# Second attention: all Q/K projections first, two of them inside the preceding front, V projections woven with the maxima

**Trace summary.** How to read it: one execution, slowest core, us unless ns; L and a number is a source line. 1 busy time by engine, 2 the same in 40 slices (tenths; PEclk the granted TensorE clock), 3 DMA queues, 4 the chain that set the end, 5 groups by cost and what they waited for, 6 DMA issues and landing times.

```text
span 1370.4 us, 26531 instructions
## 1 busy us (share of the span) xinstructions
PE 1185.6 (87%) x9782; PEld 486.0 (35%) x9782; DVE 866.3 (63%) x2491; ACT 350.0 (26%) x723; POOL 123.5 (9%) x151
## 2 busy tenths in 40 slices
PE   6799756999999994688789999999759889999982
PEld 3477422333333331333334444433323323333320
DVE  4731476767787763654888888841358657777753
ACT  4434420000000000121166666674100000000000
POOL 1100010111111100220100000000100111111100
PEclk9899887999999997799999999999869999999995
DMA  9000332047503244239514331005640533514545
GB/s 368 11 1 1 142 137 99 32 175 280 216 33 128 94 155 170 94 101 128 101 42 78 58 56 29 2 2 215 279 167 17 224 123 138 185 65 140 179 179 206
DMA packets 44521, 166.15 MB, mean 121 GB/s; under 512 B 7613, under 2 KB 14355, under 8 KB 40039
## 3 DMA queue, kind: packets, MB, share of 16 engines
q1 hardware_dynamic: 34415, 137.28, 30.3%
q0 software_dynamic: 5760, 18.88, 4.0%
q10 hardware_dynamic: 4216, 8.29, 2.7%
HBM read 786.00 MB, written 22.03 MB: 590 GB/s over the span
## 4 chain that ended last, share of the span: by engine, by line
PE 75%; DVE 12%; DMA 5%; issue 3%; ACT 3%; SPq 1%; POOL 1%; ACTq 0%; POOLq 0%; DVEq 0%
PE PS L954 28%; PE PS L972 13%; PE PS L1397 5%; PE PS L1360 4%; PE PS L1384 4%; DVE PS L1519 3%; PE PS L975 2%; PE PS L706 2%; PE PS L689 2%; PE PS L1424 2%; PE PS L1343 2%; PE PS L479 2%; PE PS L493 1%; DMA HH<-in_w 1%; PE PS L1348 1%
## 5 line engine op out<-in xcount | busy, mean ns | idle before, releaser
L954 PE MATMUL PS<-arena 128*32 128x400 f32 x3456 | 399.0, 504 | 8.0 <-DMA HH<-in_w 4.0
L954 PE MATMUL PS<-HH,arena 128*32 128x400 f32 x1152 | 398.5, 504 | 0.0
L1119 DVE STREAM_TRANSPOSE arena<-arena 32x128 f32<-32x128 f32 x544 | 164.7, 303 | 144.8 <-DMA arena<-h_scratch,RT 137.6
L954 PEld LDWEIGHTS PS<-arena 128*32 128x32 f32 x3456 | 141.4, 111 | 261.7 <-issue 257.2
L1519 DVE CUSTOM_DVE_ANT_0 PS<-PS,U 128x128 f32<-128x128 f32 (+7 forms) x256 | 188.0, 783 | 59.3 <-PE PS L1360 58.5
L1141 DVE STREAM_TRANSPOSE arena<-arena 32x192 f32<-32x192 f32 x576 | 211.4, 367 | 7.2
L972 PE MATMUL PS<-arena 128*32 128x512 f32 x1512 | 197.7, 604 | 15.0 <-DMA arena<-in_w2b 15.0
L1465 ACT ACTIVATE arena<-PS 128x512 f32<-128x512 f32 (+3 forms) x384 | 165.2, 496 | 74.0 <-PE PS L1387 48.4
L1001 ACT ACTIVATE arena<-PS 128x400 f32<-128x400 f32 x72 | 36.3, 504 | 363.4 <-PE PS L954 363.4
L954 PEld LDWEIGHTS PS<-HH,arena 128*32 128x32 f32 x1152 | 124.6, 111 | 0.0
L1360 PE MATMUL PS<-arena 96*128 96x512 bf16 (+3 forms) x384 | 104.0, 332 | 17.6 <-DVE arena L1519 13.7
(11 more groups left out here) (246 smaller groups left out, 1156.3 us busy)
## 6 DMA issues: line engine op xcount, KB each, us to landing
arena<-in_w SPq DMA_DIRECT2D x228, 1600.0 KB
arena<-in_w2a SPq DMA_DIRECT2D x114, 1536.0 KB
HH<-in_w SPq DMA_DIRECT2D x76, 1600.0 KB
HH<-in_w2a SPq DMA_DIRECT2D x38, 768.0 KB
arena<-in_w2a SPq DMA_DIRECT2D x38, 768.0 KB
arena<-in_w2b SPq DMA_DIRECT2D x152, 64.0 KB
arena<-split_scratch SPq DMA_DIRECT2D x72, 128.0 KB, 6.5
split_scratch<-arena SPq DMA_DIRECT2D x48, 128.0 KB, 2.3
```

Of the source, the lines that this page charges most:

```text
L954: mm = eng.matmul(PS[SR * j:SR * j + SR, 2 * hf + m, 0:FH], XBT[:, u, c, SR * j:SR * j + SR], W13[j][:, c // 2, m, c % 2, hf * FH:(hf + 1) ...
L1119: tr = eng.transpose(XBT[SR * b:SR * b + SR, u, :, SR * a:SR * a + SR], src[:, :, SR * b:SR * b + SR])
```

**Timings so far.**

| what | us |
|---|---|
| median of 3 runs | 1366.42 (1364.42 to 1369.72) |
| profiled execution, its time and its span | 1372.15, 1370.4 |
| TensorE matmul, VectorE, ScalarE busy | 1185.6, 866.3, 350.0 |
| all Q/K projections (L1343, 128 matmul records) | 63.6 |
| four of the eight V projections (L1348, from 617.94) | 13.97 |
| products for the maxima (L1360), all eight groups | 104.0 |
| maxima on VectorE (L1519), all eight groups | 188.0 |
| cosine/sine table (L1278), issue to landing | 4.6 |
| write of split parts (L1288), issue to landing, median and longest | 2.3, 11.9 |
| tile 3 of the front normalised (L454) | 563.07 to 563.6 |
| last tile of the front copied out, then the barrier | 568.93 to 569.5 |
| end of the last split of the first four pieces | 608.64 |
| first product for an exponential (L1384) | 686.58 |

**Task.**

```python
x = x + 0.5 * ffn0(ln(x)); x = x + attn0(ln(x)); x = x + 0.5 * ffn0(ln(x))
x = x + 0.5 * moe(ln(x))            # 8 experts, top 2, 512 -> 800 -> 512, 1024 tokens
x = x + attn1(ln(x))                # the stage that is changed
x = x + 0.5 * moe(ln(x))

def attn1(x, wq, wk, wv, wo, n_heads=32):      # T = 1024, C = 512, head size 16
    xq, xk, xv = ((x @ w.T).reshape(B, T, 32, 16) for w in (wq, wk, wv))
    xq, xk = rotary_pos_emb(xq), rotary_pos_emb(xk)      # pairs (even, odd) turned by cos, sin of the position
    scores = where(causal, einsum('bqhd,bkhd->bhqk', xq, xk) * 16 ** -0.5, -1e30)
    return einsum('bhqk,bkhd->bqhd', softmax(scores), xv).reshape(B, T, 512) @ wo.T
```

**Change tried.** The list of units is reordered: all eight Q/K pieces, in the order K and Q of one half of tokens, then of the other, come first; the reads of groups 0 and 1 are issued after pieces 4 and 6, those of groups 2 and 3 within the stretch of the maxima; the V pieces are spread over the lead of the maxima. TensorE reports the end of the first MoE stage before its front, projects pieces 0 and 1 between tiles 3 and 4 and between tiles 5 and 6 of the front, and only then waits for the barrier.

```diff
--- before.py
+++ after.py
@@ -982,8 +982,9 @@
                     down(p - 1)
             down(NSTEP - 1)
             if f == 0:
-                for i in range(NT):
-                    pe_front(eng, k + 1, i)
+                eng.drain().then_inc(stage_end, 1)
+                pe_front_attn1(eng, k + 1)
+                eng.wait_ge(stage_end, 4 * (k + 1))
 
         def act_moe(eng, link, k, f):
             eng.wait_ge(S("s_fall"), f + 1)
@@ -1158,9 +1159,9 @@
         SCALE1 = HD1 ** -0.5
 
 
-        WORK = [("qk", 1, 0, 0), ("qk", 1, 0, 1), ("qk", 0, 0, 0), ("qk", 0, 0, 1),
-                ("v", 0), ("v", 1), ("v", 2), ("v", 3), ("v", 4), ("v", 5), ("v", 6), ("v", 7),
-                ("qk", 1, 1, 0), ("qk", 1, 1, 1), ("qk", 0, 1, 0), ("qk", 0, 1, 1)]
+        WORK = [("qk", 1, 0, 0), ("qk", 0, 0, 0), ("qk", 1, 0, 1), ("qk", 0, 0, 1),
+                ("qk", 1, 1, 0), ("qk", 0, 1, 0), ("qk", 1, 1, 1), ("qk", 0, 1, 1),
+                ("v", 0), ("v", 1), ("v", 2), ("v", 3), ("v", 4), ("v", 5), ("v", 6), ("v", 7)]
         QK_AT = [w for w, it in enumerate(WORK) if it[0] == "qk"]
         STEPS1 = [(J, i) for J in range(2) for i in range(4 * J + 4)]
 
@@ -1175,13 +1176,13 @@
                 return [("r1", r), ("p3", r), ("sw", r)]
 
             plan = []
-            for w in range(4):
+            for w in range(8):
                 plan += project(w) + [("rope", w)] + (split(w - 1) if w >= 1 else [])
-            plan += split(3)
-            for w in range(4, 12):
-                plan += project(w) + [("vc", w - 4)]
-                if 5 <= w < 9:
-                    plan.append(("ld", w - 5))
+                if w == 4:
+                    plan.append(("ld", 0))
+                if w == 6:
+                    plan.append(("ld", 1))
+            plan += split(7)
 
             maxima = []
             for g in range(NG):
@@ -1210,11 +1211,11 @@
                 others.append((g + 1.06, ("turn", g, 1)))
                 if g + QRING < NG:
                     others.append((g + 1 + 2e-3, ("ld", g + QRING)))
-            for r in range(4, 8):
-                at = (r - 4) * LEAD1 / 4 - LEAD1
-                others += [(at + LEAD1 / 4 * j / 8, u) for j, u in enumerate(project(QK_AT[r]))]
-                others.append((at + LEAD1 / 4 * 0.99, ("rope", r)))
-                others += [(at + LEAD1 / 4 * (1.3 + 0.3 * j), u) for j, u in enumerate(split(r))]
+            for w in range(8, 16):
+                at = (w - 8) * LEAD1 / 8 - LEAD1
+                others += [(at + LEAD1 / 8 * j / 4, u) for j, u in enumerate(project(w))]
+                others.append((at + LEAD1 / 8 * 0.99, ("vc", w - 8)))
+            others += [(0.4 * LEAD1 - LEAD1, ("ld", 2)), (0.8 * LEAD1 - LEAD1, ("ld", 3))]
             both = sorted(maxima + others, key=lambda u: u[0])
             return plan + [u for _, u in both]
 
@@ -1322,34 +1323,52 @@
                 eng.tensor_tensor(RO[:, r % 2, 1, :], RO[:, r % 2, 1, :], TR[:, 1, :], ALU.add).then_inc(S("s_radd"), 1)
             pool_front(eng, link, k + 1)
 
+        def pe_project(eng, k, w, j):
+            at = 4 + 2 * (w % 2)
+            if j == 0 and w >= 2:
+                eng.wait_ge(S("s_rope"), done_before(w - 1, "qk"))
+                if done_before(w - 1, "v"):
+                    eng.wait_ge(S("s_vc"), done_before(w - 1, "v"))
+            if WORK[w][0] == "qk":
+                x, half, J = qk_of(w)
+                par, c = j // C, j % C
+                wcols = WQKV[:, x, c, half * 256:(half + 1) * 256].rearrange("p (m two) -> p two m", two=2)
+                mm = eng.matmul(PS[:, at + par, :], wcols[:, par], HS[k][1][:, c, J * HT_:(J + 1) * HT_],
+                                start=(c == 0), stop=(c == C - 1))
+                last = j == 2 * C - 1
+            else:
+                i = WORK[w][1]
+                mm = eng.matmul(PS[:, at, :], HS[k][1][:, j, i * P:(i + 1) * P], WQKV[:, 2, j, :],
+                                start=(j == 0), stop=(j == C - 1))
+                last = j == C - 1
+            if last:
+                mm.then_inc(S("s_proj"), 1)
+
+
+        EARLY1 = 2
+
+        def pe_front_attn1(eng, k):
+
+            for i in range(4):
+                pe_front(eng, k, i)
+            eng.wait_ge(S("s_wqkv"), 48)
+            eng.wait_ge(s_ht, NT * k + 4)
+            eng.wait_ge(S("m_yc"), NSTEP)
+            for w in range(EARLY1):
+                for j in range(2 * C):
+                    pe_project(eng, k, w, j)
+                pe_front(eng, k, 4 + 2 * w)
+                pe_front(eng, k, 5 + 2 * w)
+
         def pe_attn1(eng, k):
-            eng.wait_ge(S("s_wqkv"), 48)
             eng.wait_ge(s_ht, NT * k + NT)
             for u, n in numbered():
                 kind = u[0]
                 if u in RING_AT and RING_FREE[u]:
                     eng.wait_ge(S("s_md"), RING_FREE[u])
                 if kind == "pm":
-                    w, j = u[1:]
...
-                    if last:
-                        mm.then_inc(S("s_proj"), 1)
+                    if u[1] >= EARLY1:
+                        pe_project(eng, k, *u[1:])
                 elif kind == "max":
                     g, h, i = u[1:]
                     slot, b, wide = g % QRING, ring(u), (i + 1) * P
@@ -1623,7 +1642,8 @@
                     pe_moe(pe, k, instance(k))
                 else:
                     pe_attn1(pe, k)
-                end_stage(pe, k)
+                if not (kind == "moe" and instance(k) == 0):
+                    end_stage(pe, k)
 
 
 # ---- launch: one core; the host only lays the inputs out ----
```

**Effect.** The edit cost 0.54% of the run time.

The changed kernel takes 1374.03 us (median of 14 runs) against 1367.27 us for the kernel before (14 runs): ratio 1.0054, interval 1.0036 to 1.0071, so about 7 us slower.

A forecast was written before the change was run, and what follows sets the result against it. VectorE and ScalarE's pieces come first, then TensorE bounds the exponentials. Maxima near 588.5 + 31.8 - 3 + 28.6 + 7 = 653 us, 20 later; 13 given back, exponentials +7, their first 30 us return about 1: 1372 us, range 1357 to 1385.

The forecast's parts named there:

- The barrier comes 14 us later: End of the front: with two early projections, the stage was to end near 584 us instead of 569.6.
- The first early piece: TensorE in the front: the first projected piece could start near 565.4 us and take about 7 us.
- two tiles' transposes: TensorE in the front: transposes of tiles 4 and 5 take 2 us, those of tiles 6 and 7 another 2.
- The table load and the first rotation follow the barrier: Behind the barrier: cosine table requested only then (4.6 us), first rotation near 588.5 instead of 576.9 us.
- That the second piece is ready: Rotations behind the barrier: the second piece, already projected, was to give back 3 us.
- Four more pieces in series cost 7.16 us each: Ahead of the maxima: four added Q/K pieces on VectorE and ScalarE, 4 x 7.16 = 28.6 us.
- ScalarE's order costs 7 us: Chain of pieces: ScalarE waits for first-half writes before issuing restack reads, plus 2.7 us of issue; about 7 us new stall.
- strongest way to the other side: ScalarE's stall hides, and freed VectorE lets products run ahead; stretch of the maxima takes 33 us: -8, 1358 us.
- The stretch of the maxima shrinks from 54 to 41 us: Maxima: 27.5 us of V and 16 of score products on TensorE, some run ahead; 13 us given back.
- The exponential phase moves as a whole: TensorE bounds this phase, 124.93 us busy of 130; its start moves by +7, and so the end.

**Why the prediction was right, and where its terms were off.**

The prediction said 1372 us, within 1357 to 1385, and most likely slower; measured were 1374.03 us, 6.8 above the median before (ratio 1.0054, 1.0036 to 1.0071).

**Main cause, shown.** The loss is the two Q/K pieces projected inside the front. They stand in TensorE's order ahead of the transposes of tiles 4 to 7, which the stage's barrier waits for, so that VectorE passes it 17.5 instead of 2.3 us after its last normalised tile. Taking only them out of the changed kernel gave 1367.04 us (ratio to the kernel before 0.9993, 0.9964 to 1.0022). Adding them to the kernel before, with its first four Q/K pieces in the new order and nothing else, gave 1382.47 us (ratio 1.0098, 1.0059 to 1.0137).

- *The barrier comes 14 us later.* Predicted from 569.6 to near 584 us; measured from 2.3 to 17.5 us after the last normalised tile, +15.2. Two of its terms were off and nearly cancelled, which was luck. The first early piece was put at 7 us, read where TensorE ran at a granted clock of 1.00, and took 9.98: the granted clock was 0.50 (1.2 GHz) up to 565 us and 1.00 (2.4 GHz) from 567 us, 0.71 on average from 559 to 570 us, after a front in which TensorE ran short transposes between idle stretches (busy 4.46 of the 9 us before, also at 0.50). The second early piece took 7.04 us at a granted clock of 1.00. The Trainium skill, "TensorE: Matmul & The Clock Gate", Part 1, says that an idle array drops to 1.2 GHz; by that rule, the trace agrees. On the other side, two tiles' transposes were put at 2 us, which is what they took at 0.50; behind the early pieces they took 1.04 us.
- *The table load and the first rotation follow the barrier.* Predicted +11.6 us, measured +12.6. That the second piece is ready was to give back 3 us and gave 2.6: the third rotation starts 11.3 us after the first instead of 14.0. Being early gave no more, as VectorE has one chain to run, and its start depended on the barrier and not on TensorE.
- *Four more pieces in series cost 7.16 us each.* The rotations after the change stand 7.2 us apart wherever no transfer holds them.
- *ScalarE's order costs 7 us.* ScalarE waits for writes before it issues the restack reads. The gap was there, 6.87 us on VectorE behind the first restack reads. What the sum left out is the wait for a buffer that is still being written to DRAM: another 2.70 us stood at the last split and 0.73 at the one before it, 10.3 us together, and mostly for this reason the maxima started 23.0 us late and not 20. Besides, the 7 us could not be had by moving the read. With it issued one piece later, the gap at piece 4 vanished and one of 7.36 us opened at piece 7: 1375.07 us, nothing won. So the prediction's strongest way to the other side, that ScalarE's wait hides, would not have given much by itself. What holds the chain at the last split is the reuse of two buffers whose contents land late while restack reads are under way (in that kernel the DMA share was 1.04 from 630 to 645 us, and a write took up to 11.2 us to land, 2.3 in the median). A third buffer, beside the later read and without early pieces, brought the first maximum from 78.5 to 70.5 us after the last tile; the time went from 1365.66 (ratio 0.9983, 0.9964 to 1.0002) to 1361.26 us (0.9961, 0.9929 to 0.9992), a gain that these overlapping intervals do not secure.
- *The stretch of the maxima shrinks from 54 to 41 us.* Measured 53.7 to 40.3, and for the reason given, that the V and score products fill TensorE there: it was busy 38.20 of 40 us, against 43.15 of 54 before. The 33 us of the way to the other side were out of reach by this.
- *The exponential phase moves as a whole.* Its start was put at +7 us and came at +9.6; the difference is mostly the waits just named. From there to the output projection it took 257 us before and 256 after: TensorE, busy 124.78 of 130 us, sets its length, so the shift reached the output projection, at +8.6.

What the change was worth without its early pieces also shows: first exponential product 3.3 us earlier than before, while the median of 1367.04 us can't be told from the kernel before. The 24.2 us gap that the new order fills and the 13 us that it takes off the maxima are nearly all spent on four serial pieces (28.6 us) and on the wait behind ScalarE's restack reads (6.84 us in that kernel).

**What to carry to other kernels.**

Before filling an engine's idle time with work of the next stage, see what stands behind it in that engine's order: if a barrier, or a load issued behind it, waits for that, the filler's length lands on the path (here 17.0 us of projections moved the barrier by 15.2). Early work helps only the engine that bounds the next stage; here that was VectorE, and TensorE waited 8 us for it afterwards. And when a wait on a transfer disappears after a reorder, look for the next reuse of a buffer before booking the gain: here the wait came back two pieces on, with a DMA share of 1.04.

**What the runs showed of the hardware.**

VectorE's last step of a split (L1531, a subtraction with two SBUF inputs, 128x1024) takes about 2.33 us in five of the eight pieces of the kernel after and 1.23 us in the other three. GpSimd's rows of the kernel after tell them apart (L1322 and L1323 are the two halves of its addition; L1526 is VectorE's subtraction before L1531):

```profile
604.56 2.19 POOL L1322 TENSOR_TENSOR arena<-arena 128x512 f32<-128x512 f32 x1 [3.75 <-DVE arena L1522]
606.70 1.26 POOL L1323 TENSOR_TENSOR arena<-arena 128x512 f32<-128x512 f32 x1
...
618.88 1.27 POOL L1322 TENSOR_TENSOR arena<-arena 128x512 f32<-128x512 f32 x1 [3.75 <-DVE arena L1522]
```

```profile
604.40 1.22 DVE L1526 TENSOR_TENSOR arena<-arena 128x1024 f32<-128x1024 f32 x1
606.73 2.33 DVE L1531 TENSOR_TENSOR arena<-arena 128x1024 bf16<-128x1024 f32 x1 [1.11 <-ACT arena L1475]
...
628.00 1.23 DVE L1531 TENSOR_TENSOR arena<-arena 128x1024 bf16<-128x1024 f32 x1 [1.11 <-ACT arena L1475]
```

The step that starts at 606.73 us meets GpSimd's addition from 606.70 to 607.96 us and lasts 1.1 us longer than the one at 628.00, when GpSimd is idle; GpSimd's own addition at 604.56 us, overlapping VectorE's L1526, takes 2.19 us instead of 1.27. The Trainium skill, "SBUF — State Buffer", section "SBUF: two separate sides", says that a VectorE instruction with two SBUF inputs and a GpSimd one that reads SBUF take a shared pair of ports in turn, each for a whole instruction; by that rule, the trace agrees. The serial chain pays these 1.1 us in five of its eight pieces. No run here moved the addition off GpSimd, so what that would be worth stays open.
